# Scores one and a half units ahead, the maxima transposed in the middle of an iteration

## The edit

- First scores of a unit start at step 8 of the iteration two before it (`LEAD`, `scored`), so that one unit and a half is scored ahead, not two.
- The maxima of unit `u + 1` are transposed at step 11 (layer one) or 9 (layer two) into `ps_b`, not at step 1 into `ps_a`.
- Layer two: per iteration keys, values, maxima, norm, queries (2, 5, 9, 11, 13), instead of queries, keys, values, norm (2, 6, 10, 15). Its normalization, its sum of the experts' rows and its gathers run one unit later than before.
- Heads: half of unit 1 is scored ahead of the loop; layer two makes its identities ahead of the gathers, and TensorE waits for them only where it uses them; a fourth unit's keys and values leave the head.
- Experts' splits: ScalarE writes the high parts in two places of an iteration, GpSimd scales the raw weights before the low parts (ScalarE did).

```diff
-        Q_AT, XT_AT, WO_AT = (4, 0, 10) if routing else (2, H - 1, 11)
+        XT_AT, Q_AT, K_AT, MT_AT, V_AT, WO_AT = (0, 4, 8, 11, 12, 10) if routing else (11, 13, 2, 9, 5, 11)
+        NORM = 4 if routing else 3
+        NORM_AT = 13 if routing else 10
+        LEAD = H // 2
+
+        def scored(u, k):
+            return (u + 1, k + LEAD) if k < LEAD else (u + 2, k - LEAD)
...
                 def first_added():          # GpSimd, head of layer two
+                    identities()
                     gather(0)
-                    identities()
+                    column_of_ones()
                     gather(1, 0, 4)
...
                 def expert_low(e):          # GpSimd
-                    pool.wait_ge(e_high, 4 * e + 4)
-                    for part, raw in zip((1, 3), route.raw_parts(e)):
+                    for i, (part, raw) in enumerate(zip((1, 3), route.raw_parts(e))):
+                        pool.wait_ge(e_high, 2 * e + i + 1)
+                        nc.gpsimd.tensor_scalar(raw, raw, EXPERT_SCALE, None, ALU.mult).then_inc(e_scaled, 1)
+                        pool.wait_ge(e_scaled, 2 * e + i + 1)
                         nc.gpsimd.tensor_tensor(route.part(e, part), raw, route.part(e, part - 1), ALU.subtract).then_inc(e_low, 1)
...
-                    gather(u + 5)
-                    first_norm(u + 4)
+                    n = u + NORM
+                    gather(u + 4, 0, 5)
+                    if live(n):
+                        factors(n)
+                    gather(u + 4, 5, 8)
...
-                def expert_high(e):         # ScalarE
+                def expert_high(e, part):
                     act.wait_ge(e_loaded[e % 2], 32 * (e // 2 + 1))
-                    gu, dn = route.raw_parts(e)
-                    nc.scalar.activation(route.part(e, 0), gu, ACT.Copy, scale=EXPERT_SCALE).then_inc(e_high, 1)
-                    nc.scalar.activation(route.part(e, 2), dn, ACT.Copy, scale=EXPERT_SCALE).then_inc(e_high, 1)
-                    for raw in (gu, dn):
-                        nc.scalar.activation(raw, raw, ACT.Copy, scale=EXPERT_SCALE).then_inc(e_high, 1)
+                    nc.scalar.activation(route.part(e, part), route.raw_parts(e)[part // 2], ACT.Copy, scale=EXPERT_SCALE).then_inc(e_high, 1)
...
-                        if adding and live(u + 4) and k < 8:      # VectorE
-                            add_expert(u + 4, k)
+                        if adding and live(u + 3) and k < 8:
+                            add_expert(u + 3, k)
...
                 start(pe, counters["pe"])
-                pe.wait_ge(gp, 6)
...
                 def turn_norm(n):           # TensorE
+                    if n == 0:
+                        pe.wait_ge(gp, 5)
...
+                    if n >= AHEAD_KV and not routing:
+                        pe.wait_ge(ml_done, c1 + n - 1)
...
                     pe.wait_ge(ml_done, c1 + n)                   # in turn_maxima
                     if n == 0:
                         pe.wait_ge(bo_set, 1)
-                    pe.wait_ge(an_done, c1 + 2 * (n - 2) + 1)
+                    elif live(n + 2):
+                        pe.wait_ge(kl_done if routing else v1_done, c1 + n + 3)
                     for q in range(QT):
-                        last = nc.tensor.transpose(ps_a[0:H, 0, q * P:q * P + P], mx[:, n % 2, q, :], ident[:])
+                        last = nc.tensor.transpose((ps_b if n else ps_a)[0:H, 0, q * P:q * P + P], mx[:, n % 2, q, :], ident[:])
...
                     turn_maxima(0)                                # head of layer two
-                    for k in range(H):
+                    for k in range(LEAD):
                         scores(1, k, None)
...
-                        if live(u + 2):                           # step of TensorE
-                            scores(u + 2, h, masks)
...
+                        if live(scored(u, k)[0]):
+                            scores(*scored(u, k), masks)
                         n = u + 3
+                        if k == MT_AT and live(u + 1):
+                            turn_maxima(u + 1)
...
-                        if k == 1 and live(u + 1):
-                            turn_maxima(u + 1)
                         if k == 4 and live(u - 1):
-                            pe.wait_ge(ml_done, c1 + min(u + 2, UNITS))
...
-                        if k in (Q_AT + 4, Q_AT + 5) and live(n) and n >= AHEAD_KV:
-                            pe.wait_ge(ql_done, c1 + n + 1)
-                            key(n, k - Q_AT - 4, ps_b)
+                        if k in (K_AT, K_AT + 1) and live(n):
+                            pe.wait_ge(ql_done, c1 + n + (1 if routing else 0))
+                            key(n, k - K_AT, ps_b)
...
-                        if k in (Q_AT + 8, Q_AT + 9) and live(n) and n >= AHEAD_KV:
+                        if k in (V_AT, V_AT + 1) and live(n):
                             pe.wait_ge(kl_done, c1 + n + 1)
-                            value(n, k - Q_AT - 8, ps_b)
+                            if routing:
+                                pe.wait_ge(ml_done, c1 + n - 1)
+                            value(n, k - V_AT, ps_b)
```

More of the change, by code:

```diff
@@ L192, in attention @@
         WK, WQ, WV, WO = range(4)
-        AHEAD_KV = 4 if adding else 3
+        AHEAD_KV = 3
         def load_x(sp, n):
@@ L263, in live @@
             return 0 <= n < UNITS
-        s_at, t_at = {(n, k): n * H + k for n in range(2) for k in range(H)}, {}
+        s_at, t_at = {(n, k): n * H + k for n in range(2) for k in range(H if n == 0 else LEAD)}, {}
         for u in ITERATIONS:
@@ L403, in step @@
                             sp.wait_ge(st_done, c1 + t_at[n - KQ, H - 1] + 1)
-                        stack_queries(n)
[L405 to L411, removed]
+                        if routing:
+                            stack_queries(n)
+                        stack_keys(n)
+                    if live(u + 1):
+                        stack_maxima(u + 1)
+                    if live(u - 1):
+                        sp.wait_ge(y_done, c1 + u)
+                        for q, view in enumerate(x_out(u - 1)):
+                            sp.dma_start(view, yout[:, (u - 1) % 2, q]).then_inc(stored[(u - 1) % 2], 16)
+                    if not routing and live(n):
+                        stack_queries(n)
                     n = u - 2
@@ L515, in first_added @@
                     gather(3, 5, 8)
[L516 to L519, removed]
+                    for n in range(3):
                         add_output_bias(n)
@@ L559, in step @@
                             expert_low(e)
-                    gather(u + 5)
-                    first_norm(u + 4)
+                    n = u + NORM
[3 more added lines that the diff above has]
+                    gather(u + 4, 5, 8)
+                    if live(n):
+                        add_output_bias(n)
                     n = u - 2
@@ L676, in first_routed @@
                     copy_values(1, ps_o[:, 1])
+                    norm_high_part(1)
                     act.wait_ge(flagged, 2)
@@ L684, in first_routed @@
                     key_high(2)
+                    norm_high_part(2)
+                    maxima_high(0)
+                    query_high(2)
+                    normalize(3)
                     copy_values(2, ps_o[:, 1])
[L686 to L691, removed]
                 def first_added():
@@ L700, in first_added @@
                     copy_values(0, ps_o[:, 1])
+                    context_high(2)
                     weight_high(WO)
                     copy_values(1, ps_o[:, 1])
+                    key_high(1)
+                    context_high(3)
                     normalize(0)
-                    key_high(1)
                     norm_high_part(0)
-                    context_high(2)
                     query_high(0)
+                    copy_values(2, ps_o[:, 1])
                     key_high(2)
-                    copy_values(2, ps_o[:, 1])
-                    context_high(3)
                     normalize(1)
@@ L739, in step @@
                             norm_high(u - 2)
-                        if k == (xt_at(u) + 1) % H and live(u + 3):
+                        if k == XT_AT + 1 and live(u + 3):
                             norm_high_part(u + 3)
-                        if k == 2 and live(u + 1):
+                        if k == MT_AT + 1 and live(u + 1):
                             maxima_high(u + 1)
+                        if routing and k in HIGH_AT and 2 * u + 1 < EARLY:
+                            e, part = HIGH_AT[k]
+                            expert_high(2 * u + e, part)
                         if k == 2 and live(u - 1):
                             numerators(u - 1, 1)
-                        if k == q_at(u) + 2 and live(u + 3):
+                        if k == Q_AT + 2 and live(u + 3):
                             query_high(u + 3)
@@ L751, in step @@
                             nc.scalar.copy(ahi[:], ps_a[:]).then_inc(ahi_done, 1)
```

(105 more changed lines are left out.)

52 lines of the change are left out of this document (19 added, 33 removed).

## The computation

```python
x = x + _L0_xattn_ref(_layernorm(x), ctx_1024, ctx_1024, mask, ...)   # layer one
x = x + _L0_ffn_ref(_layernorm(x), router_w, ...)                      # 16 experts, best 4
x = x + _L1_xattn_ref(_layernorm(x), ctx_1024, ctx_1024, ...)          # layer two
x = x + _L1_ffn_ref(_layernorm(x), w_gate, w_up, w_down)
...
scores = q @ k.T * scale ; p = softmax(scores) ; out = (p @ v) @ Wo.T + bo
```

## Baseline

| what | before |
|---|---|
| median of 3 runs (lowest to highest) | 1435.01 us (1433.81 to 1439.51) |
| profiled execution, its span | 1433.08 us, 1431.3 us |
| TensorE, VectorE, ScalarE, GpSimd busy | 79%, 69%, 51%, 57% of the span |
| TensorE busy at 150 to 300 us (layer one), 1100 to 1230 us (layer two) | 136.98 of 150 us, 107.15 of 130 us |
| TensorE busy at 20 to 60 us, 900 to 960 us (heads of the layers) | 30.82 of 40 us, 31.43 of 60 us |
| granted clock in the same two | 0.70, 0.67 |
| transposes of the maxima of units 1, 3 and 4, layer two, start at | 963.01, 1011.99, 1029.35 us |

### Profiler output for the unedited kernel

The page is one execution under the profiler, slowest core; times in us unless marked ns, Lnnn a source line. Parts: engine busy times, 40 slices in busy tenths (PEclk is TensorE's granted clock), DMA queues, the critical chain, the costliest instruction groups (busy, mean ns, idle before and its releaser), DMA issues. The chain is left out here.

```text
span 1431.3 us, 34843 instructions
## 1 busy us (share of the span) xinstructions
PE 1130.1 (79%) x10915; PEld 854.2 (60%) x10916; DVE 984.6 (69%) x2344; ACT 728.9 (51%) x1395; POOL 809.1 (57%) x917
## 2 busy tenths in 40 slices
PE   5877989999970288899999993455888888649997
PEld 3455666666640177779999993334666666425554
DVE  7755878888741299788888885566888887234452
ACT  3577667676750145445555552214656666424442
POOL 4445365756566456667777764457777760035553
PEclk8898999999995599999999997657999999869999
DMA  7443452332110346543334363543675541121221
GB/s 209 106 118 96 111 92 73 87 83 58 43 46 9 87 154 165 91 128 121 121 119 123 118 166 101 126 122 92 176 195 149 140 118 55 31 89 46 88 73 60
DMA packets 139526, 149.66 MB, mean 105 GB/s; under 512 B 39888, under 2 KB 114640, under 8 KB 139352
## 3 DMA queue, kind: packets, MB, share of 16 engines
q1 hardware_dynamic: 112672, 97.51, 23.9%
q0 software_dynamic: 17920, 37.84, 11.2%
q10 hardware_dynamic: 8800, 12.59, 3.2%
HBM read 83.90 MB, written 38.40 MB: 85 GB/s over the span
## 5 line engine op out<-in xcount | busy, mean ns | idle before, releaser
L582 ACT ACTIVATE l_pt<-l_ps_t 128x512 f32<-128x512 f32 (+1 forms) x512 | 244.9, 494 | 207.7 <-PE l_ps_t L1300 203.5
L925 DVE TENSOR_REDUCE l_mx<-l_ps_s 128x2 f32<-128x512 f32 (+1 forms) x512 | 276.3, 551 | 97.3 <-PE l_ps_s L1178 93.9
L1781 PE MATMUL cp_ps_g<-cp_xt,ro_wexp 128*128 128x256 f16 x1920 | 229.7, 278 | 11.2 <-ACT cp_xt L1711 9.2
L1781 PEld LDWEIGHTS cp_ps_g<-cp_xt,ro_wexp 128*128 x1920 | 186.9, 100 | 37.7 <-issue 13.4
L1617 POOL DMA_INDIRECT cp_rows<-moe_rows,cp_now x160 | 163.8, 1024 | 74.5 <-DVE cp_now L1670 35.3
L464 POOL DMA_INDIRECT l_picked<-expert_rows,ah_slots x128 | 132.9, 1038 | 46.9 <-issue 38.7
L535 POOL DMA_INDIRECT row_tokens<-l_token_id,ro_pos x128 | 125.9, 984 | 42.5 <-issue 42.3
L1622 POOL TENSOR_TENSOR cp_a_lo<-cp_act_f,cp_a_hi 128x512 f16<-128x512 f32 x80 | 93.4, 1168 | 64.1 <-ACT cp_a_hi L1750 61.4
L1742 ACT ACTIVATE cp_sg<-cp_gate 128x512 f32<-128x512 f32 x80 | 50.4, 630 | 145.3 <-DVE cp_gate L1676 145.3
L1178 PE MATMUL l_ps_s<-ro_wexp 96*128 96x256 f16 x512 | 104.3, 289 | 20.9 <-DVE l_mx L925 8.5
L1792 PE MATMUL cp_ps_y<-ro_wexp,cp_a_hi 128*128 x640 | 110.2, 274 | 4.0 <-POOL cp_a_lo L1622 2.4
(11 more groups left out here) (271 smaller groups left out, 2795.6 us busy)
## 6 DMA issues: line engine op xcount, KB each, us to landing
expert_rows<-cp_yout SPq DMA_DIRECT2D x80, 256.0 KB
x<-l_yout SPq DMA_DIRECT2D x64, 128.0 KB
ro_wexp<-l_nat SPq DMA_DIRECT2D x96, 64.0 KB
ro_wexp<-l_nat SPq DMA_DIRECT2D x48, 128.0 KB
l_ks<-l_nat SPq DMA_DIRECT2D x96, 64.0 KB
l_qs<-l_nat SPq DMA_DIRECT2D x48, 128.0 KB
ro_raw<-in_gate_up ACTq DMA_DIRECT2D x10, 512.0 KB, 6.3
l_cin<-in_ctxT SPq DMA_DIRECT2D x16, 256.0 KB, 4.6
```

The costliest lines, as they stand in the source:

```text
L582: nc.scalar.activation(pt[:, h % 8], ps_t[:, at % 2, :, 0:span], ACT.Exp).then_inc(exp_done, 1)
L925: nc.vector.reduce_max(mx[:, n % 2, :, 8 * (k % 2) + k // 2], ps_s[:, at % 2, :, 0:span], AX_X).then_inc(max_done, 1)
L1781: last = nc.tensor.matmul(ps_g[:, b, m], route.wexp[:, bass.ds(e, 1), cols:cols + P].rearrange("p o n -> p (o n)"), xt[:, b, part, c], sta ...
```

## A guess before measuring

Bound in the attention layers by TensorE's in-order stream, where every wait is time lost: heads -12, -10, -10, splits -8, keys' wait -10, maxima +26 and +12 sum to -12, near 1423 us, range 1402 to 1444.

## On the chip

Slower: a run takes 1.1% more time than it did.

The changed kernel took 1449.41 us (median of 4 runs, 1446.17 to 1452.94), the kernel before 1434.41 us beside it; the ratio is 1.011, with a 95% interval of 1.0078 to 1.0142. On another chip it was measured again: 1448.59 against 1430.47 us, 1.0145 (1.0106 to 1.0184). The kernel before takes another time on each chip (1434, 1447, 1430 and 1449 us on the four used here), so a run is compared with the runs beside it, and stages across chips only where they agree.

The account below looks back on a forecast made before the run.

Parts of the forecast that it names:

- the heads: Ahead of the loops of layers one and two: identities first, less scoring and later gathered rows give -12, -10, -10 us.
- the experts' splits: Layer one: splits on ScalarE hold TensorE for 10.3 us; half that work going to GpSimd gives -8 us.
- a wait for the keys: Layer one, before the scores: 5.2 us in 6.7 units for unstacked keys; starting scores at step 8 gives -10 over 13 units.
- asking for the gathered rows one unit later: Layer two's first two units, 24.5 us each against 17.4 later: should give back about 10 of those 14 us.
- The maxima in layer two's bank: Layer two's loop: the projection bank's chain of turn, split and product gets one more link; net +0.9 us a unit, +12.
- a wait of 0.7 us that was to go: Layer two's loop: the wait for the bank of the outputs goes, already counted in the net +0.9 us a unit.
- Identities ahead of the gathers: Head of layer two, where TensorE stands 21.55 us: the first norm can start about 12 us earlier.
- half a unit less of scores: Both heads: scoring half of unit 1 before the loop, not all of it, takes some 5 us net from each.
- the first two units' stalls: Layer two's first two units (963.01 to 1011.99): about 10 us back by asking for gathered rows one unit later.
- Layer one's loop: Layer one's units: -8 us for the splits, -10 for the keys' wait, +26 for the maxima.
- The maxima in the projection bank: Layer one: waits of 0.9 us for the key's low part and 1.1 for the maxima's halves, 2 us a unit, +26.
- The rival given with the prediction: Bank's chain costs 3 us a unit in layer one, 1.5 in layer two, +59; heads likely give 45; about 1449 us; slower: 0.22.

## Looking back

### Why the prediction was wrong

The prediction was 1423 us, 12 us faster: the heads (what stands ahead of each layer's loop of units) were to get 32 us shorter in all, the units of the loops 38 us longer, and the experts' splits and a wait for the keys were to give 18 back. The kernel got 15 us slower, from 1434.41 to 1449.41 us. The main cause is layer two's loop: it got 37.0 us longer over eleven units, while all other stages of the profile together got 24 us shorter.

- **The step that failed: what the later norm costs in each unit was put at nothing.** The prediction counted "asking for the gathered rows one unit later" as a gain of 10 us at layer two's head. For the loop it priced only the passage of the maxima through the projection bank (the PSUM bank of norm, keys, values and queries), "+0.9 us a unit, +12", which is 10 us for eleven units. But the sums of the experts' rows and the statistics moved 16 steps later, the normalization 13, and the transposes of the norm only 12, so that three steps were left between statistics and transposes instead of seven. TensorE then waited 2.2 us for the normalization in every unit, 24.2 us in eleven. With the norm alone put one unit ahead again, the eleven units took 216.03 us in place of 232.35: 16.3 us came back. The head lost 12.2 us by it, and the kernel took 1440.99 us in place of 1448.59. So the move gained at the head about what was forecast, and lost more in the loop.
- **The same move alone slows the kernel before too.** With its norm moved just as close to the transposes it took 1465.80 us against 1447.09 us on one chip, 1.25% more, and about 14 us more in the same units, against the one profile of the kernel before, from another chip. There the wait was 1.0 us a unit, not 2.2.
- **The clock was left out.** The prediction priced each wait as its idle time. About half of the 37 us came as slower matmuls: TensorE was busy 17.7 us longer (180.98 against 163.30 us) with nearly the same number of matmuls, at a granted clock of 0.91 to 0.93 in place of 1.00. Behind the wait the clock stood at 0.50.
- **The maxima in layer two's bank: about the right size.** With the norm ahead, leaving out the passage of the maxima as well gave another 12.9 us in eleven units, 1.2 us each; the forecast was 0.9 net of a wait of 0.7 us that was to go. The 12.9 us are the link and its work together, so an upper bound of the link.
- **What stays open in layer two.** The last 6.3 us of the 35.6 (232.35 against 196.79 us before) lie nearly all in the units in which ScalarE also splits the feed-forward's weights, where TensorE waits for its exponentials up to 1.5 us. That the queries, now last in the iteration, meet this split was not tested alone. The three shares (16.3, 12.9, 6.3) hold for this order of taking apart, and the profiles behind them come from different chips, between which layer two's loop differed by up to 3.5 us for one kernel.
- **The heads: right.** Identities ahead of the gathers were to give layer two 12 us, half a unit less of scores 5 us in each layer, and the first two units' stalls 10 more, 32 in all. Layer two's head got 23.3 us shorter, up to its first output, and layer one's 7.1: 30.4 in all. The first norm of layer two started 8.2 us earlier and not 12.
- **Layer one's loop: right in mechanism, and too cheap.** The maxima in the projection bank were to cost waits of 0.9 us for the key's low part and 1.1 us for the maxima's; over 150 to 300 us the trace shows 0.8 and 1.5 us. ScalarE's splits hold TensorE no longer: 10.3 us of such waits are gone, against 8 forecast. Net of the splits and of the keys' wait the loop was to get 8 us longer; it got 13.6 (10.9 over units 0 to 11, 2.7 in the last ones). Whether the maxima alone make it longer is not settled: with layer one's order of scores and maxima taken back, the kernel took 1480.55 against 1447.09 us before, with a new wait, for the copy of the maxima behind the keys' copies.
- **The rival given with the prediction met the time by luck:** 1449 us, from a bank chain of 3 us a unit in layer one and 1.5 in layer two, less 45 us at the heads. The loops lost 1 us and 3.4 us a unit over the first eleven, the larger part by the norm and the clock, and the heads gave 30 us.

### What to carry to other kernels

When a stage is asked for later to shorten a prologue, look up, in each steady iteration, who consumes it and how many steps are left; the prologue gains once, and a wait in the loop is paid in each unit. For an in-order stream, list all links of a shared PSUM bank with their producers' queues, since a freed wait goes to the next link. Read a wait of TensorE together with the granted clock of its stretch: in the changed kernel's layer two each us of new idle time came with nearly another of slow matmuls, while with the norm ahead 4.8 us of new idle time in five units, in waits of at most 1.1 us, cost no clock.

### What the runs showed of the hardware that was not expected

- With a wait of 2.2 us in each unit of 21 us the granted clock was 0.91 in place of 1.00 over five units: it stood at 0.50 behind each wait, and the transposes there took 1.12 us in place of 0.60. A wait of 1.0 us at the same place in the order of before left it at 0.98, and five units with several waits of at most 1.1 us each at 1.00. In the later six units of the kernel with the norm ahead, where the longest wait was 1.5 us, it was 0.93.
- The kernel before took 1430 to 1449 us on four chips. Layer two's units of one kernel hardly differed between chips (233.81, 232.35 and 235.81 us for the order of after), while layer one's units in the order of before took 22.9 us on one chip and 23.9 us on another. In the order of after they took 24.8 and 24.9 us on the same two, so what the change costs layer one depends on the chip.
